# Local attention by half tiles: 192 local keys instead of 256, and the masked values in two products

### What is the reference?

```
q  = rmsnorm(rope(h @ Wq_c @ Wq_up)) * q_w        # 16 heads of 128
k  = rmsnorm(rope(h @ Wk)) * k_w;  v = h @ Wv      # one key and one value head
ck = rmsnorm(h.reshape(b, 64, 16*512) @ W_comp) * k_w   # one compressed key for 16 tokens
c_out  = softmax([q.ck/sqrt(128) where block_end < pos, sink]) @ ck
sw_out = softmax([50*tanh(q.k/sqrt(128)/50) where 0 <= pos_q - pos_k < 128, sink]) @ v
x = x + ga * ((c_out + sw_out) @ Wg @ Wo)          # Wg, Wo in four groups
```

### What was edited?

Scores and window values work on halves of a tile: 64 queries. The queries' columns are ordered by half, then head, so that a 128-column unit u is two heads of half u // 2. 64 queries with a window of 128 need 192 consecutive keys. With 64 compressed ones first, each score matmul has 256 columns, in every tile. `merge` covers only the 64 oldest and 64 newest keys: 128 x 256 elements. The mask `low` is 64 x 64, and only 64 rows of the probabilities are masked. The masked high parts go to partitions 0 to 63 and the masked low parts to 64 to 127 of one tile. Two stationary tiles hold difference parts in the matching rows, so two matmuls do what three did. `window_values` is for each half of 256 columns three whole and two masked matmuls; the first tile of a batch row leaves out the whole ones of its first half.

Around it: the layouts of k_parts and v_parts in DRAM change (values twice, as values and as differences); a tile takes 4 loads of keys instead of 3, 5 of values instead of 1, and x is loaded and stored in two halves. Values are loaded at first after the loads of `load_rest` and x after the last fold product. The compressed product reads hT in runs of 4 columns instead of 8. Buffers move: sq to the arena, v_st and x_t to places that the folding used. The compressed mask becomes one sliding table for 4 units. Output high and low copies reorder the columns back. The first tile's mask L1309 becomes two instructions of 256 elements.

```diff
-KEYS = 2 * P + NB
+KEYS = NB + 3 * R
...
-            width = 2 * P + g.blocks
-            keys = (k_st[:, g.tile_slot, 0, 0:width], k_st[:, g.tile_slot, 1, 0:width])
-            for h in range(HG):
-                query_parts = [qT[:, g.slot, part, h * P:(h + 1) * P] for part in range(2)]
-                last = three(S[:, h, 0:width], [(query_parts, keys)])
+            for u in range(HG):
+                keys = k_st[:, g.tile_slot, u // 2]
+                query_parts = [qT[:, g.slot, part, u * P:(u + 1) * P] for part in range(2)]
+                last = three(S[:, u, 0:KEYS], [(query_parts, (keys[:, 0], keys[:, 1]))])
...
-            vs = v_st[:, g.tile_slot]
-            whole = ((vs[:, 0, 0], vs[:, 0, 1]), (pp[:, g.slot, WHOLE, 0], pp[:, g.slot, WHOLE, 1]))
-            masked = ((vs[:, 1, 0], vs[:, 1, 1]), (pp[:, g.slot, MASKED, 0], pp[:, g.slot, MASKED, 1]))
-            three(O[:], [masked] if g.starts_batch else [whole, masked], stop=False)
+            vs, ps = v_st[:, g.tile_slot], pp[:, g.slot]
+            for half in range(2):
+                cols = slice(half * WG // 2, (half + 1) * WG // 2)
+                if not (g.starts_batch and half == 0):
+                    three(O[:, cols], [((vs[:, 2 * half], vs[:, 2 * half + 1]), (ps[:, HIGH, cols], ps[:, LOW, cols]))],
+                          start=half == 0, stop=False)
+                for n in range(2):
+                    pe.matmul(O[:, cols], vs[:, 4 + 2 * half + n], ps[:, MASKED, cols],
+                              start=g.starts_batch and half == 0 and n == 0, stop=False)
...
-            up = kons[:, K_UP:K_UP + P].bitcast(U32).unsqueeze(1).broadcast_to([P, HG, P])
-            dve.copy_predicated(S_NOW, up, S_PREV).then_inc(s["merged"], 1)
+            take = kons[:, K_TAKE:K_TAKE + R].bitcast(U32).unsqueeze(1).broadcast_to([P, HG, R])
+            dve.copy_predicated(S_OLD, take, S_NEW).then_inc(s["merged"], 1)
...
-            dve.tensor_tensor(pp[:, g.slot, MASKED, 1].rearrange("p (h n) -> p h n", h=HG),
-                              pp[:, g.slot, WHOLE, 1].bitcast(F32).rearrange("p (h n) -> p h n", h=HG),
-                              low.unsqueeze(1).broadcast_to([P, HG, P]), ALU.mult).then_inc(s["pm_lo"], 1)
+            dve.tensor_tensor(pp[R:P, g.slot, MASKED].rearrange("p (h n) -> p h n", n=R),
+                              pp[0:R, g.slot, LOW].bitcast(F32).rearrange("p (h n) -> p h n", n=R),
+                              low.unsqueeze(1).broadcast_to([R, WG // R, R]), ALU.mult).then_inc(s["pm_lo"], 1)
...
-                inside = kons[:, K_INSIDE:K_INSIDE + P].unsqueeze(1).broadcast_to([P, HG, P])
-                dve.tensor_tensor(prob[:, g.j, :, 0:P], prob[:, g.j, :, 0:P], inside, ALU.mult).then_inc(s["w_masked"], 1)
-                wait(dve, "w_masked", g.c + 1 + GPT * FIRST_OF_BATCH.index(g.m))
+                for half in range(2):
+                    inside = kons[:, K_INSIDE + half * P:K_INSIDE + (half + 1) * P].unsqueeze(1).broadcast_to([P, 2, P])
+                    inner = prob[:, g.j, 2 * half:2 * half + 2, 0:P]
+                    dve.tensor_tensor(inner, inner, inside, ALU.mult).then_inc(s["w_masked"], 1)
+                wait(dve, "w_masked", 2 * (g.c + 1 + GPT * FIRST_OF_BATCH.index(g.m)))
...
         units.stored(sp)
         for t in range(2):
-            load(t, t)
+            load_keys(t, t)
         units.load_rest(sp)
         sp.wait_ge(units.sd_done, 1)
+        for t in range(2):
+            load_values(t, t)
+        sp.wait_ge(units.f_lo, H)
         for t in range(2):
             load_x(t, t)
...
-                          hT[:, :, k, :, at], start=(m == 0 and k == 0), stop=False)
+                          halves[:, :, k, :, at], start=(m == 0 and k == 0), stop=False)
```

More of the change, by code:

```diff
@@ L77, in since, with token_rows, half_rows @@
     return not isinstance(value, int) or value > 0
-def token_rows(x, tile):
-    rows = x[bass.ds(tile * P, P), :] if not isinstance(tile, int) else x[tile * P:(tile + 1) * P, :]
+def token_rows(x, tile, half):
+    first = tile * P + half * R
+    rows = x[bass.ds(first, R), :] if not isinstance(tile, int) else x[first:first + R, :]
     return rows.rearrange("(n m) c -> m n c", m=M)
+def half_rows(half):
+    return slice(half * R, (half + 1) * R)
 def build_program(nc, x_in, W_qkv, Wq_up, W_comp, q_w, k_w, sink, W_go,
@@ L1062, in scores @@
             wait(pe, "qT_lo", g.n())
-            wait(pe, f"k_in{g.tile_slot}", g.loaded(48))
+            wait(pe, f"k_in{g.tile_slot}", g.loaded(64))
             wait(pe, "tanhed", g.n(1))
@@ L1095, in window_values @@
         def window_values(g):
-            wait(pe, f"v_in{g.tile_slot}", g.loaded())
+            wait(pe, f"v_in{g.tile_slot}", g.loaded(80))
             wait(pe, "p_lo", g.n())
@@ new lines, in load_values @@
+        def load_values(t, slot):
+            free("cv_mm", GPT * (t - 1))
+            for half in range(2):
+                sp.dma_start(v_st[:, slot, 2 * half:2 * half + 2].bitcast(F32),
+                             v_parts[0][bass.ds((t + t // TPB) * P + half * R, P)]).then_inc(s[f"v_in{slot}"], 16)
+            both = v_parts[1][bass.ds(t * P, P)]
+            sp.dma_start(v_st[0:R, slot, 4:8].rearrange("p (h a) n -> p h (a n)", h=2).bitcast(F32),
+                         both.rearrange("(h r) a n -> r h (a n)", h=2)).then_inc(s[f"v_in{slot}"], 16)
+            for part in range(2):
+                sp.dma_start(v_st[R:P, slot, 4 + part:8:2].bitcast(F32),
+                             both[:, 1 - part].rearrange("(h r) n -> r h n", h=2)).then_inc(s[f"v_in{slot}"], 16)
@@ L1459, in load @@
             sp.dma_start(ck_st[:, slot].bitcast(F32),
                          ck_parts[bass.ds(t // TPB, 1)].rearrange("t p a n -> (t p) a n")).then_inc(s[f"c_in{slot}"], 16)
+        def load(t, slot):
+            load_keys(t, slot)
+            load_values(t, slot)
         def store(t, slot, nth):
             sp.wait_ge(s["x_done"], t + 1)
-            sp.dma_start(token_rows(x_mid, t), x_t[:, slot]).then_inc(s[f"x_out{slot}"], 16)
-            sp.wait_ge(s[f"x_out{slot}"], 16 * nth + 16)
+            for half in range(2):
+                sp.dma_start(token_rows(x_mid, t, half), x_t[half_rows(half), slot]).then_inc(s[f"x_out{slot}"], 16)
+            sp.wait_ge(s[f"x_out{slot}"], 2 * 16 * nth + 2 * 16)
@@ L1811, in _table @@
     pos, end = np.arange(SEQ), np.arange(NB) * M + M - 1
-    mask = np.where(end[None, :] < pos[:, None], 0.0, -1e30).reshape(TPB, P, NB)[:, i]
-    t[:, K_CMASK:K_PERSIST] = mask.transpose(1, 0, 2).reshape(P, TPB * NB)
+    hidden = np.where(end[None, :] < pos[:, None], 0.0, -1e30)[0:P]
+    slide = np.zeros((P, HG, NB + SLIDE), np.float32)
+    for u in range(HG):
+        slide[:, u, SLIDE:] = hidden[(u // 2) * R + local]
+    t[:, K_CMASK:K_PERSIST] = slide.reshape(P, HG * (NB + SLIDE))
     return t
-_SMALL = ["L0_attn_q_norm_w", "L0_attn_k_norm_w", "L0_attn_sink"]
+_SMALL = ["L0_attn_q_norm_w", "L0_attn_k_norm_w"]
 _LAST = ["L0_ffn_s_down", "L0_c"]
```

163 lines of the change are left out of this document (91 added, 72 removed).

### Where does the old version spend its time?

One profiled execution on the slowest core, in us unless ns is written; L12 is line 12 of the kernel. 1 busy time (PEld: TensorE's weight loads), 2 busy tenths in 40 slices (PEclk: granted clock), 3 DMA queues, 4 the chain that ended last, 5 costly groups with the idle time before them and its releaser, 6 DMA issues. The chain is left out here.

```text
span 997.5 us, 16004 instructions
## 1 busy us (share of the span) xinstructions
PE 925.0 (93%) x4766; PEld 775.7 (78%) x4766; DVE 667.1 (67%) x1248; ACT 576.8 (58%) x1565; POOL 562.5 (56%) x759
## 2 busy tenths in 40 slices
PE   4988898799999999999999999999859899999996
PEld 4987776578888888887788888888638688888885
DVE  4464568688888888888988888888736433232312
ACT  0445445577777777777777777777345523324221
POOL 0165001588888888888888888887404222222222
PEclk9999899899999999999999999999969999999998
DMA  8656667013123131230241312321080020020101
GB/s 271 189 202 229 246 212 256 6 33 130 27 56 138 44 114 48 59 129 27 55 139 43 114 48 59 130 78 65 12 336 1 1 72 14 1 85 1 43 0 44
DMA packets 52738, 93.66 MB, mean 94 GB/s; under 512 B 9920, under 2 KB 29376, under 8 KB 49728
## 3 DMA queue, kind: packets, MB, share of 16 engines
q1 hardware_dynamic: 42192, 65.30, 20.6%
q10 hardware_dynamic: 10480, 27.47, 7.7%
HBM read 75.33 MB, written 26.08 MB: 102 GB/s over the span
## 5 line engine op out<-in xcount | busy, mean ns | idle before, releaser
L1032 PE MATMUL banks<-fold,aoT 128*128 128x512 f32 x768 | 192.6, 399 | 1.4 <-DVE aoT L1238 1.4
L1635 PE MATMUL banks<-hT,w_hi 128*128 128x512 f32 x704 | 173.5, 399 | 12.0 <-ACT hfull L1660 10.0
L1783 POOL TENSOR_TENSOR gus<-arena,gus 128x512 fp32r<-128x512 f32 x43 | 64.8, 1507 | 189.2 <-ACT gus L1683 189.2
L1635 PEld LDWEIGHTS banks<-hT,w_hi 128*128 128x128 f32 x704 | 133.0, 192 | 42.6 <-ACT hfull L1660 11.4
L1032 PEld LDWEIGHTS banks<-fold,aoT 128*128 128x128 f32 x768 | 139.4, 188 | 29.2 <-DVE aoT L1238 1.8
L1032 PE MATMUL banks<-k_st,qT 128*128 128x320 f32 (+6 forms) x768 | 121.2, 307 | 0.0
L1749 DVE SCALAR_TENSOR_TENSOR arena<-banks,sg,arena 128x512 f32<-128x512 f32 x44 | 33.1, 751 | 131.3 <-ACT arena L1678 131.3
L1032 PEld LDWEIGHTS banks<-k_st,qT 128*128 128x128 f32 x768 | 107.1, 188 | 0.5 <-DVE qT L1283 0.5
L1678 ACT ACTIVATE arena<-banks,sg 128x512 f32<-128x512 f32 x44 | 30.2, 687 | 123.5 <-PE banks L1635 123.5
L1032 PE MATMUL banks<-pp,v_st 128*128 128x512 f32 x360 | 99.2, 409 | 0.0
L1599 PE MATMUL banks<-w_hi,gus 128*128 128x512 f32 x352 | 87.3, 390 | 1.4 <-DVE gus L1754 1.1
(11 more groups left out here) (189 smaller groups left out, 1960.6 us busy)
## 6 DMA issues: line engine op xcount, KB each, us to landing
arena<-in_wq_blocks ACTq DMA_DIRECT2D x8, 1056.0 KB, 4.9
wq_words<-in_wq_blocks ACTq DMA_DIRECT2D x8, 1056.0 KB, 7.0
w_lo<-wq_words SPq DMA_DIRECT2D x11, 768.0 KB, 9.8
go_raw<-in_w_go SPq DMA_DIRECT2D x16, 512.0 KB, 6.1
arena<-in_L_attn_h SPq DMA_DIRECT2D x16, 256.0 KB, 5.5
comp_raw<-in_w_comp SPq DMA_DIRECT2D x16, 256.0 KB, 5.4
v_parts<-v_out ACTq DMA_DIRECT2D x4, 1024.0 KB, 4.5
k_st<-k_parts SPq DMA_DIRECT2D x32, 128.0 KB, 2.6
```

The source lines that it names most:

```text
L1032: last = pe.matmul(out, lhs[a], rhs[b], start=start and q == 0 and u == 0, stop=stop and q == n - 1 and u == 2)
L1635: last = pe.matmul(GU[2 * (n % 2) + w][:], parts[a][:, PLACE[h], cols], hT[:, c % 2, x, k], start=(k == 0 and q == 0), stop=(k == KC - 1 a ...
L1783: pool.tensor_tensor(gus[:, n % 2, 1], gu[:, n % 2], gus[:, n % 2, 0].bitcast(F32), ALU.subtract).then_inc(gu_lo, 1)
```

### How fast was the old version?

| what | value |
|---|---|
| median of 3 runs | 999.84 us (998.05 to 1000.38) |
| profiled execution | 999.27 us, its span 997.5 us |
| granted clock of TensorE in it | 0.979 of full |
| front, attention, feed-forward (from the timeline) | 0 to 165, 165 to 728, 728 to 997.5 us |

### What was expected?

TensorE was taken to bound attention groups (8.14 us), with a 2.10 us floor inside. Terms -13.4 - 1.4 - 2.9 - 3.2 - 2.2 + 1.0 + 0.3 = -21.8 took 999.27 to 977.5 (978 beside the median); range 967 to 991.

### What happened to the run time?

The edit saved 1.1% of the run time.

| | before | after |
|---|---|---|
| median of 13 runs each | 1000.0 us (998.05 to 1003.71) | 987.88 us (984.8 to 995.53) |
| ratio to before | | 0.9885, 95% interval 0.9861 to 0.9909 |
| profiled execution, its span | 999.27, 997.5 us | 991.93, 990.2 us |
| 61 intervals of the attention stage | 503.0 us | 493.9 us |

The change makes the kernel faster by 12.1 us; forecast were 22, with 967 to 991 as the range. The time lies in the range, near its slow end, and about half of the gain is missing.

A forecast was written before the change was run, and what follows sets the result against it.

The forecast's parts named there:

- (a): Attention stage: VectorE's masked product meets GpSimd's, 0.45 us more in the pc chain; 987 to 990 us; chance 14%.
- (c): Kernel's front: compressed read at half speed or late first modulation load costs more; 986 to 991 us; chance 8%.
- Floor of 2.10 us from L1083 to L1092: Probability to compressed transposes on TensorE: transposes, ScalarE's copy and VectorE's difference set 2.10 us, untouched by the change.
- (b): Attention stage: narrower scores count in full if copy and difference come earlier, 12.4 us more; 965 us; chance 5%.
- Scores, -1.4: Score products at 256 columns: groups of 320 gain 0.14 us, of 312 about 0.04; 1.4 saved, the rest hidden.
- Window values, -13.4: Window products on TensorE: ten of 256 columns take 1.23 us instead of 1.47; 0.24 in 56 groups, 13.4 saved.
- (d): Window products: weight loads not hidden by 256 columns, ten take 1.9 us instead of 1.47; slower, 1015; chance 4%.
- x_t waits, -2.9: Groups where GpSimd adds x_t: TensorE's waits for pc shrink by about 0.25 us; 2.9 saved (0 to 5).
- First tiles, -3.2: First-tile groups, bound by the mask chain: start 0.3 and merge 0.27 saved, second mask 0.1 added; 3.2 us saved.
- Opening and drain, -2.2: Ends of the attention stage: w_go loads sooner 0.6 us, waits for the merge chain 1.6; 2.2 saved (0 to 4).
- Front, +1.0: Start of kernel: eight half-tile x loads on SP delay the first modulation load by 1.0 us (0 to 2.6).

The follow-up runs named there:

- the reorder: One head of the output projection put ahead of the compressed transposes: on the kernel before 996.17 us against 999.86, on the kernel after 976.17 against 999.86.
- the last experiment: The kernel after with the four masked window products left out except in first tiles, six products instead of ten: 982.85 us against 1001.72 (0.9804).

### Why was the prediction half right?

- **The number.** The forecast's own range from its terms was 968 to 986, and 987.88 lies outside it. What takes it in is the room left for rivals (a) and (c), up to 991, and neither happened as described: the ordinary groups lost nothing to the collision, and the front nothing. That the time lies in the stated range is in part luck.
- **Floor of 2.10 us from L1083 to L1092: right.** 2.11 at the median of the ordinary groups with scores of 256 columns, in six kernels without the reorder (2.16 with x_t moved, 2.19 with six window products). It was the step that kept the forecast from 13.8 us for the scores; rival (b) is out.
- **Scores, -1.4: mis-sized, -3.0** by the run that had them alone. The ordinary groups gave less than I counted, and the groups where pc is late gave what I had not counted here but under x_t.
- **Window values, -13.4: mis-sized.** The ten take 1.27, not 1.23, and six take 1.46 on the mean of 56 groups, not 1.47: 0.19 a group, which in 56 groups would be 10.6 (and 0.18 of it reaches the period). The step that failed is the price of 0.123 by products from a long row. The ten come at 0.118 each, but the first needs 0.20; of the six of 512 the first needs 0.315 and the others 0.23. So each run of products behind the transposes pays some 0.08 once, whatever its width, and the six pay as much as the ten; three of 512 in 0.78, seven of 256 in 0.91 and six of 256 in 0.79 (the last experiment) fit it too. The measured 1.47 has this start in it, the 1.23 has not. The 0.20 a group from the isolated price of the Trainium skill (TensorE: Matmul & The Clock Gate, Back-to-back issue gap), 11.4 us, came nearer, but by luck: its totals, 1.30 and 1.09, are both too low by about 0.17, which cancels. Rival (d), a weight load that is not hidden, is out: 0.12 each.
- **x_t waits, -2.9: wrong, about nothing.** Behind x_t alone a group fell by 0.33, of which the window explains 0.19: 0.9 in six groups. Behind x_t and the words it fell by 0.06 where the window alone should have given 0.19: 0.9 lost again in seven. The step that failed is "waits in the groups with x_t shrink by about 0.25": I read all 12 waits as one kind, held by merge and logits, and never looked at what ended the wait ahead of cs in one of each. In half of them it was ScalarE's issue of two transfers; the run that moved it gave the 3.6 us.
- **First tiles, -3.2: wrong in sign,** +1.4 in the seven intervals with a mask, the opening's two included. The gains were there (logits 0.35 sooner, merge 0.15 shorter from start to start). Lost were 0.38 and 0.50. I priced the second mask instruction by its elements, at 0.1 in all, which it costs where GpSimd is silent (0.08), and did not ask what GpSimd would do in the gap. And I gave the collision only to rival (a), though it was the gain that brought L1299 from 3.33 us after the probability transposes, behind GpSimd's, to 2.84, into it. With both taken away the group takes 8.14, and 8.1 was forecast.
- **Opening and drain, -2.2: right in kind, small.** The drain gave 0.8. From the first fold product to the first query product the three kernels with the old loads took 43.8, 44.7 and 46.5 us, the ten with the new ones 42.7 to 44.8, on the mean 43.1: 1.9 less. The two ranges overlap, and that this is the order of the loads was not tried by itself.
- **Front, +1.0: no cost found.** The eight half-tile loads do hold SP for 5.13 us instead of 2.60, and the first modulation load is issued at 6.97, but TensorE's first product starts at 13.7 on the mean of the one kind and 13.6 of the other (13.51 to 13.94 in three profiles, 12.85 to 14.17 in ten). The compressed product's runs of 4 cost nothing (a pair 0.25, as before). Rival (c) is out.
- **The sum.** The terms of the stage came to -20.9 with the first tiles; 9.1 less is what the intervals show. The 12.1 of the medians has 3 more, of which the opening may be 1.9; the rest is within what the start differs by.

### What carries over to other kernels?

A saving counts only in those groups of a loop whose last wait it shortens: sort the periods by kind, and follow one wait of each kind back to its first cause before a term is multiplied by a count. Where a floor by another engine hides a saving on the bounding engine, look for independent work to put into it: one head of the projection there gave back more than the change itself had in this stage. A step that makes one engine's instruction come earlier can bring it into a neighbour's use of a shared port; look for what runs at its new time, and don't cut an instruction in two where another engine waits for the gap.

### What did the runs show of the hardware?

- A VectorE product with both inputs in SBUF took 0.69 us alone (mean 691 ns where GpSimd's counterpart was cut to 64 columns), 930 ns on the mean in the kernel after, and up to 1.81 us inside a GpSimd instruction; GpSimd's subtraction took 0.62, or 1.00 behind VectorE. A VectorE product of 256 elements took 0.42 with GpSimd silent and 0.84 when GpSimd had begun ahead of it.
- Products of 256 columns ran at 0.118 us in a row of ten that changes its weights each time, and those of 512 at 0.23 in a row of six, at a granted clock of 1.00 in this stage; the first behind transposes needed 0.08 more at both widths. Why was not tried.
- Two transfers issued by ScalarE kept it idle for 0.89 us (issues of 0.36 and 0.55), and moved to the end of its step they cost the kernel nothing that the intervals show.
